# First chunks by token halves, and a new order of ScalarE's conversions, norm 2's transposes and Silu's table load

### Which function is being tuned?

```python
x = L0_attn_x                                   # 16 x 512 x 256, f32
x = x + 0.5 * ffn(layernorm(x))                 # the same FFN weights twice
x = x + attention(layernorm(x))
x = x + 0.5 * ffn(layernorm(x))

def ffn(x):                                     # int weights 768 x 256, times 1/127
    gate = einsum('bsd,hd->bsh', x, wg)
    up = einsum('bsd,hd->bsh', x, wu)
    return einsum('bsh,dh->bsd', silu(gate) * up, wd)

def attention(x):                               # one head of 256
    q, k, v = x @ wq.T + bq, x @ wk.T + bk, x @ wv.T + bv
    q, k = rope(q), rope(k)
    return softmax(q @ k.T / sqrt(256)) @ v
```

### Which lines change?

Chunks 0 and 1 go by token halves, as four parts: chunk 0's first half stands ahead of norm 0's second half, and chunk 1's first half ahead of chunk 0's second. VectorE and ScalarE are ordered to match: norm 0's first half is normalised ahead of the second half's statistics, and ScalarE takes its high part ahead of the first weight conversion. There are 28 + 4 warm-up transposes before, 22 + 8 after. ScalarE's conversions and weight checks during streams 0 and 1 get other places: two of down's three move behind norm 1's second high part, two of q, k and v ahead of it. Norm 2's transposes stand side by side behind chunk 9. In stream 2 the first scores come one chunk earlier, with GpSimd's `query_lo` and `rotate` of batch 1 exchanged. Silu's table load moves from ahead of norm 5's first normalisation to behind its high part. TensorE's program drops `known`, and waits where it stood; it also waits by name for down's weights and for the low parts of q, k and v.

```diff
@@ -97,15 +97,15 @@
 
 
 PLAN = steps_of("""
-    warm 28, norm 0 0, warm 4, norm 0 1, chunk 0, chunk 1, norm 1 0, chunk 2, chunk 3, chunk 4, norm 1 1, chunk 5, chunk 6, down 0 0,
-    down 0 1, down 0 2, chunk 7, down 0 3, norm 2 0, chunk 8, chunk 9, norm 2 1, chunk 10, chunk 11, project 0 0,
-    project 0 1, down 1 0, down 1 1, values 0, down 1 2, down 1 3, score 0 0, norm 3 0, score 0 1, prob 0 0,
-    score 0 2, weigh 0 0, prob 0 1, score 0 3, norm 3 1, weigh 0 1, prob 0 2, project 1 0, weigh 0 2, prob 0 3,
-    weigh 0 3, norm 4 0, project 1 1, norm 4 1, values 1, chunk 12, chunk 13, chunk 14, score 1 0, score 1 1,
-    chunk 15, prob 1 0, chunk 16, chunk 17, prob 1 1, weigh 1 0, score 1 2, weigh 1 1, score 1 3, prob 1 2,
-    down 2 0, down 2 1, prob 1 3, norm 5 0, weigh 1 2, down 2 2, weigh 1 3, down 2 3, chunk 18, chunk 19, chunk 20,
-    chunk 21, norm 5 1, chunk 22, flag, chunk 23, chunk 24, chunk 25, chunk 26, chunk 27, chunk 28, down 3 0,
-    chunk 29, down 3 1, down 3 2, down 3 3
+    warm 22, norm 0 0, warm 8, part 0 0, norm 0 1, part 1 0, part 0 1, part 1 1, norm 1 0, chunk 2, chunk 3, chunk 4,
+    norm 1 1, chunk 5, chunk 6, down 0 0, down 0 1, down 0 2, chunk 7, down 0 3, chunk 8, chunk 9, norm 2 0, norm 2 1,
+    chunk 10, chunk 11, project 0 0, project 0 1, down 1 0, down 1 1, values 0, down 1 2, down 1 3, score 0 0,
+    norm 3 0, score 0 1, prob 0 0, score 0 2, weigh 0 0, prob 0 1, score 0 3, norm 3 1, weigh 0 1, prob 0 2,
+    project 1 0, weigh 0 2, prob 0 3, weigh 0 3, norm 4 0, project 1 1, norm 4 1, values 1, chunk 12, chunk 13,
+    score 1 0, score 1 1, chunk 14, prob 1 0, chunk 15, chunk 16, chunk 17, prob 1 1, weigh 1 0, score 1 2, weigh 1 1,
+    score 1 3, prob 1 2, down 2 0, down 2 1, prob 1 3, norm 5 0, weigh 1 2, down 2 2, weigh 1 3, down 2 3, chunk 18,
+    chunk 19, chunk 20, chunk 21, norm 5 1, chunk 22, flag, chunk 23, chunk 24, chunk 25, chunk 26, chunk 27,
+    chunk 28, down 3 0, chunk 29, down 3 1, down 3 2, down 3 3
 """)
 
 
@@ -154,32 +154,32 @@
 
 STEPS = {
     "scalar": steps_of("""
-    gate_up_weight_hi 0, norm_hi 0 0, norm_hi 0 1, gate_up_weight_hi 1, silu 0, gate_up_weight_hi 2, silu 1,
-    hidden_hi 0, gate_up_weight_hi 3, norm_hi 1 0, silu 2, hidden_hi 1, gate_up_weight_hi 4, silu 3, hidden_hi 2,
-    gate_up_weight_hi 5, down_weight_hi 0, silu 4, down_weight_hi 1, qkv_weight_hi 0, down_weight_hi 2,
-    hidden_hi 3, norm_hi 1 1, silu 5, hidden_hi 4, weight_check 0, hidden_hi 5, silu 6, weight_check 1,
-    qkv_weight_hi 1, weight_check 2, qkv_weight_hi 2, hidden_hi 6, silu 7, normalise 2 0, norm_hi 2 0, hidden_hi 7,
-    silu 8, normalise 2 1, silu 9, hidden_hi 8, norm_hi 2 1, silu 10, weight_check 3, hidden_hi 9, silu 11,
+    norm_hi 0 0, gate_up_weight_hi 0, gate_up_weight_hi 1, norm_hi 0 1, gate_up_weight_hi 2, silu 0,
+    gate_up_weight_hi 3, silu 1, hidden_hi 0, norm_hi 1 0, gate_up_weight_hi 4, gate_up_weight_hi 5, silu 2,
+    hidden_hi 1, silu 3, down_weight_hi 0, qkv_weight_hi 0, hidden_hi 2, qkv_weight_hi 1, silu 4, hidden_hi 3,
+    norm_hi 1 1, silu 5, hidden_hi 4, down_weight_hi 1, down_weight_hi 2, hidden_hi 5, silu 6, qkv_weight_hi 2,
+    weight_check 0, hidden_hi 6, silu 7, normalise 2 0, weight_check 1, hidden_hi 7, silu 8, weight_check 2,
+    normalise 2 1, silu 9, norm_hi 2 0, hidden_hi 8, norm_hi 2 1, silu 10, weight_check 3, hidden_hi 9, silu 11,
     weight_check 4, hidden_hi 10, hidden_hi 11, exp_table, rotated_hi 0 0, values_hi 0, rotated_hi 0 1, norm_hi 3 0,
     exponent 0 0, prob_hi 0 0, exponent 0 1, prob_hi 0 1, exponent 0 2, norm_hi 3 1, exponent 0 3, prob_hi 0 2,
     normalise 4 0, prob_hi 0 3, norm_hi 4 0, normalise 4 1, rotated_hi 1 0, norm_hi 4 1, values_hi 1, tanh 12,
-    rotated_hi 1 1, tanh 13, hidden_hi 12, exponent 1 0, tanh 14, hidden_hi 13, tanh 15, exponent 1 1, tanh 16,
-    prob_hi 1 0, hidden_hi 14, tanh 17, prob_hi 1 1, hidden_hi 15, hidden_hi 16, exponent 1 2, hidden_hi 17,
-    prob_hi 1 2, exponent 1 3, silu_table, normalise 5 0, prob_hi 1 3, norm_hi 5 0, silu 18, silu 19, normalise 5 1, silu 20,
+    rotated_hi 1 1, tanh 13, hidden_hi 12, exponent 1 0, tanh 14, hidden_hi 13, prob_hi 1 0, hidden_hi 14, tanh 15,
+    exponent 1 1, tanh 16, tanh 17, prob_hi 1 1, hidden_hi 15, hidden_hi 16, exponent 1 2, hidden_hi 17, prob_hi 1 2,
+    exponent 1 3, normalise 5 0, prob_hi 1 3, norm_hi 5 0, silu_table, silu 18, silu 19, normalise 5 1, silu 20,
     hidden_hi 18, silu 21, hidden_hi 19, norm_hi 5 1, silu 22, hidden_hi 20, silu 23, hidden_hi 21, hidden_hi 22,
-    silu 24, hidden_hi 23, silu 25, silu 26, hidden_hi 24, hidden_hi 25, silu 27, hidden_hi 26, silu 28,
-    hidden_hi 27, silu 29, hidden_hi 28, hidden_hi 29
+    silu 24, hidden_hi 23, silu 25, silu 26, hidden_hi 24, hidden_hi 25, silu 27, hidden_hi 26, silu 28, hidden_hi 27,
+    silu 29, hidden_hi 28, hidden_hi 29
 """),
     "vector": steps_of("""
-    statistics 0 0, statistics 0 1, normalise_early 0 0, normalise_early 0 1, norm_lo 0 0, norm_lo 0 1,
-    statistics 1 0, hidden 0, normalise_early 1 0, hidden 1, statistics 1 1, hidden 2, norm_lo 1 0,
-    normalise_early 1 1, hidden 3, hidden 4, norm_lo 1 1, hidden 5, hidden_lo 4, hidden_lo 5, fed 0 0, hidden 6,
-    fed 0 1, statistics 2 0, fed 0 2, hidden 7, fed 0 3, statistics 2 1, norm_lo 2 0, hidden 8, hidden 9, norm_lo 2 1,
+    statistics 0 0, normalise_early 0 0, statistics 0 1, norm_lo 0 0, normalise_early 0 1, statistics 1 0,
+    norm_lo 0 1, normalise_early 1 0, hidden 0, hidden 1, statistics 1 1, hidden 2, norm_lo 1 0, hidden 3,
+    normalise_early 1 1, hidden 4, norm_lo 1 1, hidden 5, hidden_lo 4, hidden_lo 5, fed 0 0, hidden 6, fed 0 1,
+    statistics 2 0, fed 0 2, hidden 7, fed 0 3, statistics 2 1, hidden 8, hidden 9, norm_lo 2 0, norm_lo 2 1,
     hidden 10, hidden 11, rope_products 0 0, rope_products 0 1, fed 1 0, fed 1 1, statistics 3 0, values_lo 0,
     key_lo 0, fed 1 2, fed 1 3, normalise_early 3 0, row_max 0 0, norm_lo 3 0, statistics 3 1, row_max 0 1,
     prob_lo 0 0, normalise_early 3 1, row_max 0 2, attended 0 0, prob_lo 0 1, row_max 0 3, norm_lo 3 1, attended 0 1,
     statistics 4 0, prob_lo 0 2, rope_products 1 0, prob_lo 0 3, attended 0 2, attended 0 3, statistics 4 1,
-    norm_lo 4 0, rope_products 1 1, norm_lo 4 1, values_lo 1, opening 12, total, hidden 12, key_lo 1, opening 13,
+    norm_lo 4 0, rope_products 1 1, norm_lo 4 1, values_lo 1, opening 12, total, key_lo 1, opening 13, hidden 12,
     row_max 1 0, hidden 13, row_max 1 1, opening 14, hidden 14, opening 15, hidden 15, prob_lo 1 0, opening 16,
     hidden 16, opening 17, hidden 17, attended 1 0, prob_lo 1 1, row_max 1 2, attended 1 1, statistics 5 0,
     row_max 1 3, prob_lo 1 2, fed 2 0, fed 2 1, attended 1 2, prob_lo 1 3, fed 2 2, norm_lo 5 0, attended 1 3,
@@ -191,7 +191,7 @@
     hidden_lo 3, qkv_weight_lo 0, hidden_lo 6, inverse_std 2 0, qkv_weight_lo 1, qkv_weight_lo 2, inverse_std 2 1,
     hidden_lo 7, value_bias 0, hidden_lo 8, hidden_lo 9, hidden_lo 10, hidden_lo 11, rotate 0 0, rotate 0 1,
     query_lo 0, inverse_std 3 0, inverse_std 3 1, value_bias 1, inverse_std 4 0, rotate 1 0, inverse_std 4 1,
-    query_lo 1, rotate 1 1, hidden_lo 12, hidden_lo 13, hidden_lo 14, hidden_lo 15, hidden_lo 16, hidden_lo 17,
+    rotate 1 1, query_lo 1, hidden_lo 12, hidden_lo 13, hidden_lo 14, hidden_lo 15, hidden_lo 16, hidden_lo 17,
     inverse_std 5 0, inverse_std 5 1, hidden_lo 18, hidden_lo 19, hidden_lo 20, hidden_lo 21, hidden_lo 22,
     hidden_lo 23, hidden_lo 24, hidden_lo 25, hidden_lo 26, hidden_lo 27, hidden_lo 28, hidden_lo 29
 """),
...
@@ -761,20 +760,13 @@
                 return product
 
             def program(run):
-                reached = {}
-                wait, reuse = waits(pe, run, reached)
-
-                def known(semaphore, count, whole):
-
-                    reached[semaphore] = max(reached.get(semaphore, 0), run * whole + count)
+                wait, reuse = waits(pe, run)
                 ffn_passes = 3 if run else 2
 
                 def bank_free(step):
 
                     reuse(out_taken, earlier_in_bank(step, BANK[step], OUTS), len(OUTS))
                     reuse(turned_lo, earlier_in_bank(step, BANK[step], TURNS), len(TURNS))
-
-                    known(turned_hi, earlier_in_bank(step, BANK[step], TURNS), len(TURNS))
                     if BANK[step] in CHUNK_BANKS:
 
                         last = max(m for kind, m, *_ in PLAN[:PLAN.index(step)] if kind == "chunk" and m % 2 == CHUNK_BANKS[BANK[step]])
@@ -807,49 +796,39 @@
                     if halves[-1] == halves_of(m)[-1]:
                         last.then_inc(ready, 1)
 
+                SIDES = ((GATE, gate_ps, gate_ready), (UP, up_ps, up_ready))
+
+                def weights_of(m):
+
+                    if run == 0 and m < CHUNKS:
+                        wait(gate_up_ready, m + 1, CHUNKS)
+
+                def part(m, half):
+
+                    tokens = tokens_of((half,))
```

(83 more changed lines are left out.)

### Where does the old version spend its time?

How to read it: one execution, slowest core, us unless ns; L and a number is a source line. 1 busy time by engine, 2 the same in 40 slices (tenths; PEclk the granted TensorE clock), 3 DMA queues, 4 the chain that set the end, 5 groups by cost and what they waited for, 6 DMA issues and landing times.

```text
span 133.5 us, 2194 instructions; the slowest of 8 cores (132.5 to 133.5 us)
## 1 busy us (share of the span) xinstructions
PE 125.1 (94%) x794; PEld 110.7 (83%) x794; DVE 88.7 (66%) x227; ACT 72.6 (54%) x144; POOL 64.6 (48%) x75
## 2 busy tenths in 40 slices
PE   5969999999999999999997989999999899999990
PEld 5958885998888899779787778888999799999980
DVE  0388794884665867988896886867979167354321
ACT  4037999975889135055541284637376631977300
POOL 2222295329899859715326349303358002467510
PEclk9999999999999999999999999999999999999998
DMA  4899960000000000000000000000000000300022
GB/s 136 150 336 279 356 202 0 0 2 2 0 5 0 0 0 0 0 0 5 0 0 0 0 2 5 0 0 0 0 0 0 5 0 0 157 0 5 0 79 79
DMA packets 3033, 6.02 MB, mean 45 GB/s; under 512 B 592, under 2 KB 720, under 8 KB 3024
## 3 DMA queue, kind: packets, MB, share of 16 engines
q1 hardware_dynamic: 3024, 5.90, 14.5%
HBM read 4.85 MB, written 1.05 MB: 44 GB/s over the span
## 4 chain that ended last, share of the span: by engine, by line


## 5 line engine op out<-in xcount | busy, mean ns | idle before, releaser
L444 POOL TENSOR_TENSOR hid_lo<-hid,hid_hi 128x512 fp32r<-128x512 f32 (+1 forms) x28 | 29.2, 1060 | 22.7 <-ACT hid_hi L534 22.7
L667 DVE TENSOR_TENSOR hid<-gated,up_ps 128x512 f32<-128x512 f32 (+1 forms) x30 | 17.4, 580 | 11.8 <-PE up_ps L760 6.9
L432 POOL TENSOR_TENSOR rstd<-var_eps,minus_half 128x2 f32<-128x2 f32 x12 | 9.4, 785 | 30.4 <-DVE var_eps L627 30.4
L760 PE MATMUL gate_ps<-xt_hi,gate_up_hi 128*128 128x512 f32 (+1 forms) x62 | 17.0, 356 | 0.3 <-ACT xt_hi L513 0.3
L525 ACT ACTIVATE gated<-gate_ps 128x512 f32<-128x512 f32 (+1 forms) x24 | 11.7, 489 | 10.2 <-PE gate_ps L760 9.5
L760 PE MATMUL gate_ps<-xt_lo,gate_up_hi 128*128 128x512 f32 (+1 forms) x62 | 16.5, 347 | 0.0
L760 PE MATMUL up_ps<-xt_hi,gate_up_hi 128*128 128x512 f32 (+1 forms) x62 | 16.2, 342 | 0.0
L760 PE MATMUL up_ps<-xt_lo,gate_up_hi 128*128 128x512 f32 (+1 forms) x62 | 16.1, 342 | 0.0
L534 ACT ACTIVATE hid_hi<-hid 128x512 fp32r<-128x512 f32 (+1 forms) x30 | 15.8, 540 | 0.3 <-DVE hid L667 0.3
L621 DVE BATCH_NORM_STATS2 bn<-resid 128x6 f32<-128x256 f32 x24 | 9.0, 417 | 5.7 <-DMA resid<-x 5.5
L760 PEld LDWEIGHTS gate_ps<-xt_lo,gate_up_hi 128*128 128x128 f32 x62 | 10.6, 189 | 1.9 <-DVE xt_lo L650 0.4
(11 more groups left out here) (133 smaller groups left out, 337.9 us busy)
## 6 DMA issues: line engine op xcount, KB each, us to landing
gate_up_int<-gate_up SPq DMA_DIRECT2D x6, 256.0 KB, 7.0
resid<-x SPq DMA_DIRECT2D x4, 256.0 KB, 5.8
turned_qk<-down SPq DMA_DIRECT2D x1, 768.0 KB, 9.8
cross<-qkv SPq DMA_DIRECT2D x2, 256.0 KB, 10.0
rope_sb<-rope SPq DMA_DIRECT2D x1, 512.0 KB, 10.0
out<-resid SPq DMA_DIRECT2D x1, 512.0 KB, 2.6
out<-resid SPq DMA_DIRECT2D x2, 256.0 KB, 2.0
prob<-qkv SPq DMA_DIRECT2D x1, 256.0 KB, 10.4
```

Source lines behind the costliest of these rows:

```text
L432: nc.gpsimd.tensor_tensor(rstd[:, half], var_eps[:, half], minus_half[:], ALU.pow).then_inc(rstd_ready, 1)
L444: nc.gpsimd.tensor_tensor(hid_tile(hid_lo, m), hid[:, m % 3, tokens], hid_tile(hid_hi, m).bitcast(F32), ALU.subtract).then_inc(hid_lo_read ...
L667: nc.vector.tensor_tensor(hid[:, m % 3, tokens], gated[:, m % 2, tokens], up_ps[m % 2][:, tokens], ALU.mult).then_inc(hid_ready, 1)
L760: product = nc.tensor.matmul(out, lhs_t, rhs, start=(first and n == 0), stop=(last and n == len(terms) - 1))
```

### How fast was the old version?

| | before |
|---|---|
| median of 3 (range) | 134.89 us (134.81 to 135.2) |
| profiled execution | 135.39 us, its span 133.5 us (8 cores: 132.5 to 133.5) |
| TensorE products | 125.1 us busy, 94% |
| VectorE | 88.7 us, 66% |
| ScalarE | 72.6 us, 54% |
| GpSimd | 64.6 us, 48% |
| granted clock of TensorE, core means | 0.995 to 1.000 |

### Faster or slower?

Run time stayed within half a per cent, down by 0.48%.

The changed kernel takes 134.23 us, the kernel before 134.97 us (medians of 20 runs each); the ratio is 0.9952, with a 95% interval of 0.9941 to 0.9963.

A forecast was written before the change was run, and what follows sets the result against it. TensorE, busy 94% of the span, was taken to set the time; 1.1 (start) + 0.5 (chunk 6) + 0.5 (norm 2 and table) = 2.1 us of 134.89, so 132.8 us, 8 times in 10 between 131.7 and 134.2.

The forecast's parts named there:

- the start: At the kernel's beginning: chunk 0 can start near 8.1 us instead of 9.68, so chunk 2 starts about 1.1 us earlier.
- TensorE sets the time: Whole span: TensorE is busy 94%, so starting the first chunk earlier or closing a gap moves the end by as much.
- Chunk 6: At chunk 6: its 0.29 us gap and late second pair improve as two ScalarE conversions move back, 0.5 us.
- Norm 2 and the table: Waits for norm 2's normalised tile (0.4 us) and probabilities behind Silu's table load (0.7) mostly go: 0.5 likely, 0.8 best.
- The strongest way to the other side: Start's gain returns as waits at chunks 2 to 6 and first down product, batch 1's scores wait: 135.3 us; slower 0.07.
- The waits that TensorE now carries out: On TensorE: some waits it now carries out instead of knowing them count against the gain, each small, no total given.

### Why was the prediction wrong?

The main cause of the small gain is a collision of VectorE and GpSimd at norm 1's second half, which the new orders brought about. GpSimd does three subtractions of 1.30 us in a row there (the low parts of chunks 0 to 2), VectorE has to normalise two tiles beside them, and TensorE waits for the second tile: 1.17 us are lost in the stretch from norm 1's first transposes to chunk 5. Moving one step of GpSimd, so that it pauses while VectorE normalises, took that stretch from 7.46 to 6.27 us and the kernel from 134.23 to 133.16 us. Two steps of the prediction failed: the start, forecast to bring 1.1 us, brought nothing (norm 1 began 0.3 us later), and this collision was in no term of the sum. By the medians of the 8 cores, 0.30 us were lost up to norm 1's first transposes and 1.17 in the collision's stretch; 0.86 came back between chunk 5 and the first down product, 0.21 at norm 2 and 0.88 at the table load: 0.5 us of gain in the trace, 0.7 in the time.

- **TensorE sets the time, and a gain ahead travels to the end.** Right. From the first q product to stream 2's down products the length is 60.7 us in the traces of both kernels and of all six variants, whenever it begins, and the gains of the stretches add up to the end (-0.48 against -0.49 us).
- **The start was to bring 1.1 us at chunk 2.** This is the step that failed first. The prediction expected the first product at 8.1 us instead of the 9.68 that it read off the slowest core, where the chain happened to be late. The median of the 8 cores was 8.88, and the changed kernel has 8.66, because it now waits for the conversion of the first weights. On four of its cores that one waits for their transfer, on the other four it starts straight behind the high part that the new order puts ahead of it on ScalarE. And norm 0's second transposes, formerly done ahead of the first product, now stand between products, with a wait of 0.28 us for the low part in the slowest core's trace: the stretch up to norm 1's first transposes grew from 4.10 to 4.62 us. So norm 1 begins 0.3 us later, not 1.1 earlier. With the old start and all else as changed, the kernel took 133.48 us, but that isn't the price of the start: it also broke up GpSimd's row, and the collision was gone. Up to norm 1's first transposes, ahead of the collision, the traces can be compared directly: their median over the cores is 12.99 to 13.28 us in the five traces with the new start and 12.64 to 12.97 in the three with the old one. The new start was ahead in none, so it is worth nothing there.
- **Norm 1's second half wasn't in the sum at all.** The change puts its normalisation behind the product hidden 3 on VectorE; the prediction passed over it. But even this isn't the cause by itself: with the step put back ahead, the time was 134.48 us and the wait as long. A tile that VectorE starts well inside a subtraction of GpSimd ends only with it, within 0.2 us: it takes 0.41 us alone and up to 1.45 us here. Before, the second tile ended with the second subtraction, at 18.53 us, ahead of TensorE; after, it ends with the third, at 20.2, and TensorE waits 0.93 us. ScalarE's new order isn't needed for this: with its conversions in the old order the wait was 0.85 us. The Trainium skill, on the page "SBUF — State Buffer", section "Who interferes with whom", says that VectorE in a 2-port mode, which `tensor_scalar` can enter, contends with GpSimd: "Whoever issues first gets the shared pair for the whole instruction", and the other one is blocked. The trace agrees with the blocking: 1.45 us for a tile of 0.41, ending with a subtraction of 1.30. It doesn't show the mode. GpSimd lost next to nothing (3.93 us for three).
- **Chunk 6 was to bring 0.5 us, from ScalarE's conversions.** The stretch from chunk 5 to the first down product did shrink, by 0.86 us, but in this kernel not by that mechanism: with the conversions in their old order it took 3.74 us all the same, and the kernel 134.39. TensorE comes to chunk 5 so late that ScalarE has caught up anyway. The reasoning itself holds where TensorE is on time: with the old start, the new order of the conversions was worth 0.55 us (133.48 against 134.03).
- **Norm 2 and the table were to bring 0.5 us together.** They brought more, 0.21 and 0.88, but both waits that the prediction named belong to other places. The 0.4 us wait for a normalised tile stands in front of norm 4's second transposes, and the 0.7 us wait for transposed probabilities stands in batch 0, at 72 us, where no table is loaded. Both are unchanged. These are the two lines on the slowest core of the kernel before (core 2):

```profile
72.01 0.39 PE L760 MATMUL up_ps<-v_hi,pt_hi 128*128 128x256 f32 x1 [0.69 <-ACT pt_hi L566]
...
77.31 0.84 PE L793 MATMUL turn_ps<-ident,xn 128*128 128x128 f32 x4 [0.42 <-ACT xn L506]
```

- **What norm 2 and the table really gave.** At norm 2, TensorE had no wait. Its first half's transposes, though, took 0.59 us up to the next product on core 7 (31.47 to 32.06) and take 0.44 behind chunk 9, and one interruption of the chunks is saved; no run put this back alone. What the table load of 1.28 us held up was the normalisation of norm 5's first half. It is seen as a wait of only 0.38 us, but its second tile was late too: from the start of these transposes to the next product it took 0.68 us (104.59 to 105.27), and 0.36 in the changed kernel. With the wait and the late tile gone, the two stretches went from 3.92 to 3.38 and from 10.32 to 9.98 us. In its new place the load holds up nothing: ScalarE stands idle for 2.11 us behind it (core 7). With the load put back alone the kernel took 135.27 us, the time of before. So the table's 0.88 us alone is more than the whole measured gain, and the term of norm 2 and the table was mis-sized, at 0.5 for 1.1.

This is how the load reads before the change, on core 7 (timeline):

```profile
102.34 0.19 ACT L556 ACTIVATION_READ_ACCUMULATOR prob<-att_ps,exp_bias 128x1 f32 x1
102.55 1.28 ACT L480 ACT_TABLE_LOAD   x1
...
103.84 0.20 ACT L480 ACTIVATE table_probe<-ones 128x1 f32<-128x1 f32 x1
103.95 1.08 ACT L506 ACTIVATE xn<-resid,shift,rstd 128x256 f32<-128x256 f32 x2
...
104.59 0.93 PE L793 MATMUL att_ps<-ident,xn 128*128 128x128 f32 x4 [0.38 <-ACT xn L506]
...
105.27 0.36 PE L760 MATMUL out_ps<-v_hi,pt_hi 128*128 128x256 f32 x1
```

And how the same place reads in the changed kernel, on core 7, with the normalisation 1.49 us earlier:

```profile
102.37 0.19 ACT L555 ACTIVATION_READ_ACCUMULATOR prob<-att_ps,exp_bias 128x1 f32 x1
102.46 1.08 ACT L505 ACTIVATE xn<-resid,shift,rstd 128x256 f32<-128x256 f32 x2
...
104.07 0.60 PE L782 MATMUL att_ps<-ident,xn 128*128 128x128 f32 x4
...
104.43 0.36 PE L759 MATMUL out_ps<-v_hi,pt_hi 128*128 128x256 f32 x1
```

- **The strongest way to the other side** was waits at chunks 2 to 6 that give the start's gain back. It named the right stretch and the wrong engine: not the transfers or ScalarE, but VectorE behind GpSimd. The scores one chunk earlier neither cost nor gave anything (60.74 us in both).
- **The waits that TensorE now carries out** were left out of the sum as small. They cost 0.1 us at most: with the first two streams' orders all as before and only TensorE's new program left there, the three stretches up to the first down product took 4.09, 6.27 and 4.70 us, against 4.10, 6.29 and 4.60.

Without the collision, the forecast of 2.1 us would nearly have been met, and by luck: the kernel with GpSimd's pause is 2.0 us under the kernel before (133.16 against 135.16), with 0.0 from the start instead of 1.1, 0.8 from chunk 5 to the first down product instead of 0.5, and 1.1 from norm 2 and the table instead of 0.5.

What stays open is the 0.3 us between the kernel with the pause (133.16 us) and the one with the old start (133.48 us), as the intervals of the two overlap. The traces have it behind norm 1, in the stretches up to chunk 5 (6.27 against 6.42) and from there to the first down product (3.77 against 4.04), so the new start may help the other engines by a little that isn't shown.

### What carries over to other kernels?

Where VectorE normalises from SBUF to SBUF beside an unbroken row of GpSimd's subtractions, that row is a wall for it, though not for its products that read PSUM (0.69 us in the same row): look at what VectorE has in that time that TensorE waits for, and open a pause there; here one reordered step of a half-idle engine was worth 0.8% of the kernel. Read landmarks on all cores before an early wait is priced: the slowest core had its first product at 9.68 us, the median core at 8.88. Look up where in the span a wait stands before a change is credited with closing it: two of the waits priced here lay elsewhere. And a reordering of one engine (here ScalarE's conversions) has to be judged together with the arrival of the engine that waits for it; it was worth nothing in the changed kernel and 0.55 us in the one with the old start.

### What was not expected of the hardware?

- A normalisation of 128x256 on VectorE took 0.41 us alone and 1.45 us beside GpSimd's subtractions of 1.30 us, and it ended with a subtraction whether VectorE came to the pair of tiles at 17.5 or at 18.1 us (2.82 and 2.04 us for the two). A tile that started 0.27 us ahead of a subtraction's end still took 0.42 us (16.80 us, the kernel before).
- The table load is 1.28 us in the trace, and the next operation of ScalarE starts at its end (103.84 us), so a switch delays what follows by 1.49 us with the small probe behind it (102.46 to 103.95). The Trainium skill, "ScalarE: Activation LUTs", section "What ACT_TABLE_LOAD costs", gives about 1.28 us for the load, which agrees, and another 1.38 us of draining, which this trace doesn't show; the measurement decides.
- The first weights' conversion begins anywhere from 7.08 to 8.29 us on the 8 cores before, with equal programs: a spread of 1.2 us at the start, larger than the whole effect of the change.
